# The sigmoid's lowering and limit, moved from VectorE to GpSimd in a quantised feed-forward layer

## What was changed

The lowering and limit of the sigmoid (L1998) leaves VectorE's program and becomes a program of GpSimd. A new semaphore, `sig_q`, tells VectorE that it is done. GpSimd had no work in this region.

```diff
     def gated(dve, link, m):
-        dve.wait_ge(g("sig_up"), m + 1)
-        s = b.sig[:, m % 2, :]
-        link(dve.tensor_scalar(s, s, -ROUND, 65535.0, ALU.add, ALU.min))
+        dve.wait_ge(g("sig_q"), m + 1)
         link(dve.scalar_tensor_tensor(gate[:, m, :], b.sig[:, m % 2, :], 1.0 / 65536.0, gate[:, m, :],
                                       ALU.mult, ALU.mult))
         g_done = dve.tensor_reduce(b.fmax[:, 0, m:m + 1], gate[:, m, :], X, ALU.max, apply_absolute_value=True)
...
         act.wait_ge(g("scales"), 2)
         for m in range(FC):
             raised(m, 3)
+
+    @block.gpsimd
+    def _(pool):
+        for m in range(FC):
+            pool.wait_ge(g("sig_up"), m + 1)
+            s = b.sig[:, m % 2, :]
+            pool.tensor_scalar(s, s, -ROUND, 65535.0, ALU.add, ALU.min).then_inc(g("sig_q"), 1)
```

## The computation

```python
def act_qdq(x):
    qmax = 2.0 ** (ACT_BITS - 1) - 1.0
    scale = jnp.maximum(jnp.max(jnp.abs(x)) / qmax, 1e-12)
    return jnp.clip(jnp.round(x / scale), -qmax - 1.0, qmax) * scale

def fixed_qdq_u16(x):
    scale = 1.0 / 65536.0
    return jnp.clip(jnp.round(x / scale), 0.0, 65535.0) * scale
...
up = act_qdq(x @ lpbq_dequant(w_up).T)
gate = act_qdq(x @ lpbq_dequant(w_gate).T)
sig = fixed_qdq_u16(jax.nn.sigmoid(gate))
gate = act_qdq(gate * sig)
o = act_qdq(gate * up)
return o @ lpbq_dequant(w_down).T
```

## Baseline

| | |
|---|---|
| median of 3 runs | 2351.05 us |
| profiled execution | 2352.02 us, span 2350.2 us |
| busy over the span | PE 80%, DVE 56%, ACT 41%, POOL 16% |
| first pass of the region, from ACT's first raising to the scale's first step | 909.19 to 957.36 us |
| of 917 to 951 us (34.00 us) | DVE busy 33.39, ACT 27.38, POOL 0, PE 0 |

### Profiler output for the unedited kernel

How to read it: one execution, slowest core, us unless ns; L and a number is a source line. 1 busy time by engine, 2 the same in 40 slices (tenths; PEclk the granted TensorE clock), 3 DMA queues, 4 the chain that set the end, 5 groups by cost and what they waited for, 6 DMA issues and landing times. The chain is left out here.

```text
span 2350.2 us, 34546 instructions
## 1 busy us (share of the span) xinstructions
PE 1889.3 (80%) x13155; PEld 1381.3 (59%) x13155; DVE 1318.0 (56%) x2826; ACT 952.4 (41%) x2591; POOL 384.2 (16%) x387
## 2 busy tenths in 40 slices
PE   6888878788888594069899899999988888885990
PEld 2555566676666341064678775677866666664560
DVE  6788844444445547843755614745536488467345
ACT  2122234332324247411755523737516833861332
POOL 0244410000000001024530001420020012003005
PEclk9999979898999797589999999999999899898995
DMA  5000055050310100021000000000020100002334
GB/s 183 1 0 1 0 212 212 2 208 5 144 70 1 41 1 0 0 73 47 2 2 18 1 1 1 2 1 2 1 63 24 51 20 34 2 1 68 100 106 119
DMA packets 66717, 106.77 MB, mean 45 GB/s; under 512 B 13792, under 2 KB 48823, under 8 KB 66551
## 3 DMA queue, kind: packets, MB, share of 16 engines
q1 hardware_dynamic: 63194, 96.04, 12.1%
q0 software_dynamic: 3072, 8.39, 1.2%
q10 hardware_dynamic: 288, 0.13, 0.0%
HBM read 52.20 MB, written 52.35 MB: 44 GB/s over the span
## 5 line engine op out<-in xcount | busy, mean ns | idle before, releaser
L587 ACT ACTIVATE second_P<-banks,second_most 128x120 f32<-128x120 f32 (+2 forms) x512 | 193.3, 418 | 32.1 <-DVE second_most L625 26.8
L625 DVE TENSOR_REDUCE second_most<-banks 128x2 f32<-128x256 f32 (+1 forms) x192 | 104.2, 585 | 51.0 <-PE banks L513 50.9
L609 POOL TENSOR_TENSOR second_P<-second_P,second_ri 128x256 f32<-128x256 f32 (+1 forms) x128 | 102.7, 828 | 183.4 <-DVE second_ri L630 183.3
L625 DVE TENSOR_REDUCE third_most<-banks 128x2 f32<-128x512 f32 x128 | 81.1, 685 | 90.6 <-PE banks L501 90.4
L587 ACT ACTIVATE third_P<-banks,third_most 128x256 f32<-128x256 f32 x256 | 118.4, 492 | 15.4 <-DVE third_most L625 15.4
L1774 POOL TENSOR_TENSOR sq_out<-S,q 128x512 f32<-128x512 f32 x64 | 90.6, 1422 | 182.9 <-ACT S L1756 182.9
L587 ACT ACTIVATION_READ_ACCUMULATOR second_P<-banks,second_most 128x1 f32 x512 | 118.1, 233 | 0.0
L501 PE MATMUL banks<-second_kT,second_qT 16*128 16x120 f32 (+2 forms) x1024 | 98.8, 321 | 1.3 <-issue 1.1
L1756 ACT ACTIVATE S<-work 128x512 f32<-128x512 f32 x64 | 40.4, 631 | 145.3 <-DVE work L1671 145.3
L1706 PE MATMUL banks<-work,minus_same_block 128*128 128x512 f32 x128 | 71.8, 645 | 32.2 <-DVE work L1663 32.2
L249 POOL TENSOR_TENSOR first_rstd<-first_mv,minus_half 128x2 f32<-128x2 f32 x32 | 22.5, 702 | 460.5 <-DVE first_mv L237 460.5
(11 more groups left out here) (463 smaller groups left out, 4676.7 us busy)
## 6 DMA issues: line engine op xcount, KB each, us to landing
rows<-zero_rows SPq DMA_DIRECT2D x4, 9728.0 KB, 30.0
xr<-rows SPq DMA_DIRECT2D x47, 128.0 KB, 2.1
rows<-yr SPq DMA_DIRECT2D x47, 128.0 KB, 1.7
first_mask_u<-in_mask SPq DMA_DIRECT2D x16, 240.0 KB, 2.9
first_maskT_u<-in_maskT SPq DMA_DIRECT2D x8, 480.0 KB, 6.1
xT_all<-in_xT SPq DMA_DIRECT2D x4, 512.0 KB, 7.1
x_all<-in_x SPq DMA_DIRECT2D x1, 2048.0 KB, 14.2
f<-in_w2f SPq DMA_DIRECT2D x2, 1024.0 KB, 8.8
```

The costliest lines, as they stand in the source:

```text
L587: act.activation(b.P[s][:, at_j, cols], ps[:, at_j, cols], ACT.Exp, bias=b.most[s][:, at_j, n * TILES + t:n * TILES + t + 1], accum_out=b. ...
L609: pool.tensor_tensor(exps, exps, b.ri[s][:, t, head:head + 2].unsqueeze(2) .to_broadcast([P, 2, cols.stop - cols.start]), ALU.mult).then_i ...
L625: dve.tensor_reduce(dst, src, X, ALU.max, negate=True).then_inc(g(L + "_mx", s), 1)
```

## Measured

Change in run time: +1.3%.

The changed kernel took 2383.45 us, the median of 5 runs (2381.37 to 2388.26), against 2351.05 us before (still the median with two more runs, 5 from 2349.21 to 2357.55): the ratio is 1.0134, 95% interval 1.0114 to 1.0155. It is 32.4 us slower.

A forecast was written before the change was run, and what follows sets the result against it. VectorE was taken to bound the first pass at 7.10 us a cycle, falling to 5.9 to 6.0, level with ScalarE. Terms -3.3 + 0.8 - 1.2 + 0.2 = -3.5 us took 2351.05 to 2347.5 us, range 2343 to 2353.

The forecast's parts named there:

- 3.5 us of gain: First pass, wholly on the path: the move to GpSimd shortens it by 3.5 us, the rest of the kernel unchanged.
- Which engine sets the pace: First pass: VectorE sets it, gate lowerings starting 7.10 us apart, while ScalarE idles 1.17 us before its tanh.
- that the pass lies on the path: First pass: its 3.5 us gain counts in full, since the second pass waits for the scale.
- the count of tiles that gain: First pass: not all six; three middle cycles gain about 1.1 us each, the last tile 1.22; the start loses 0.8.
- 4.5 us of relief: First pass: 3.3 us from the three middle cycles and 1.2 us from the last tile, before losses.
- Its sum: First pass: -3.3 + 0.8 - 1.2 + 0.2 = -3.5 us, for middle cycles, start, and last tile's gain and give-back.
- GpSimd's price: Moved sigmoid lowering and limit: about 2 us per tile on GpSimd, as a like operation took 1.98 us.
- What GpSimd's work does to VectorE: First pass: VectorE sheds 1.22 us per tile, its cycle falling from 7.10 to 5.88 us.
- a cycle of 6.55 us: First pass, smaller-gain case: VectorE's gate lowering holds GpSimd up 1.29 us per operation, shared by two cycles; gain near 1 us.
- The strongest other side: First pass: sharing SBUF with VectorE stretches GpSimd's operation to about 5 us; cycle 7.4 us, time 2357 us; no separate chance.

## Review

### Why the prediction was wrong

The kernel became 32.4 us slower, 2351.05 to 2383.45 us, where 3.5 us of gain was forecast. The main cause: the moved operation, an add and a min on 128 x 2048, takes 7.08 us on GpSimd, and VectorE's fast lowering of the next gate tile stands still until about its end, so that the tanh and raising on ScalarE, the operation on GpSimd and the end of VectorE's lowering come one after the other. From tanh to tanh a cycle grew from 7.1 to 12.2 us and the pass from 48.17 to 77.96 us. With a multiplication in place of the min the operation took 1.90 us and the pass 48.61 us: all but 0.4 us of the pass's loss hangs on the long operation.

Point by point:

- **Which engine sets the pace, and that the pass lies on the path: right, but the count of tiles that gain was too low.** VectorE's starts were 7.1 us apart, and the 29.8 us by which the pass grew are found in the total's 32.4. With the moved operation left out altogether the pass fell by 7.56 us, 1.26 us at each of the six tiles, and the time from 2352.55 to 2344.89 us; the forecast had counted 4.5 us of relief, in three cycles and the last tile. Its sum also gave back only 0.2 us at the last tile where its text says 0.8; with 0.8 it would have been -2.9 us, which changes nothing in the account.
- **GpSimd's price: wrong, and the step that failed first.** It was taken as about 2 us from an operation "of the same kind and size" that took 1.98 us. The size was the same, the pair of operators was not: add and multiplication there, add and min here. The trace before held the right row, an add and a min on a 128 x 2048 tile in a later stage, with 7.10 us each, 3.6 times the row that was used.
- **What GpSimd's work does to VectorE: wrong in direction.** The forecast counted 1.22 us off VectorE's cycle, priced no hold-up of VectorE, and took it that GpSimd might be the one held up, by 1.29 us, which made a cycle of 6.55 us and still a gain. In the trace GpSimd starts 0.49 us before VectorE's lowering in the steady cycles, and VectorE is the one that stands: 7.67 us for 1.29. As the next tanh waits for just this lowering, GpSimd's whole time stands between two tanhs. With the quick multiplication on GpSimd the lowering still took 2.49 us and the cycle 4.03 + 1.90 + 1.11 = 7.04 us, level with the 7.1 before, and the pass was 0.4 us longer, so the gain of 3.5 us would have failed even at the forecast price (ratio of the times 1.0017, interval 0.9999 to 1.0034).
- **The strongest other side: the right worry, sized too small.** It supposed that sharing SBUF stretches GpSimd's operation to 5 us, a cycle of 7.4 us and 2357 us. The operation was long by itself, not stretched, and the cycle was 12.2 us. Two terms were short: with 7.08 us for GpSimd that chain, which spreads ScalarE's 4.02, GpSimd's 7.08 and VectorE's 2.3, 2.3 and 1.3 us over two tiles, comes to about 8.5 us (an estimate from these rows), and the rest is VectorE's standing still.

Two experiments separate the standing still from mere waiting for a result. In the kernel before, with VectorE's work untouched and GpSimd doing six such operations on a tile that nobody read, the pass took 76.19 us and the kernel 2383.11 us, nearly the loss of the change without any wait for GpSimd's result. In the changed kernel, with the lowering turned into a form that also writes out a maximum (its scale left out), it ran at 2.29 us in the midst of GpSimd's 7.49 us, and the pass fell from 77.96 to 66.64 us. So the standing still accounts for at least 11.3 us of the pass's 29.8. The other 18.5 us remained without it, with the long operation still in the chain of results and each lowering 1.0 us slower; how they divide between the two wasn't measured.

The Trainium skill, "SBUF — State Buffer", section "Who interferes with whom", states that VectorE and GpSimd share a pair of SBUF ports, that whichever takes it first holds it for its whole instruction while the other is blocked, and that VectorE's two-port forms (those that use the shared pair beside its own) are concerned but not the form that writes out its accumulator. By that rule a lowering that comes second ends its own length, 1.29 us, after GpSimd; the traces agree but for 0.2 us (it ended 1.08 us after GpSimd's end, at 1.90 and at 7.08 us of GpSimd, and with the accumulator it took 2.29 us both alone and beside GpSimd). A product with two inputs that came second ended before GpSimd did, which is told below; there the measurement decides. The Trainium skill, "GPSIMD Engine Reference", section "Engine selection", calls elementwise add, multiplication and max with one input "roughly line-rate" on GpSimd. The add with multiplication agrees as far as these rows go (1.90 to 1.98 us, where VectorE's took 1.29); the max alone doesn't (5.37 us), and there the measurement decides. The add with min took 7.08 us.

### What to carry to other kernels

Before an operation is moved to GpSimd, look for a row of the profile with the same pair of operators on that engine, not only the same instruction name and size. Then look at what VectorE does at that moment: if it is a fast one-input operation that another engine waits for, as the lowering was here, count GpSimd's whole time into that chain, whether or not anybody reads GpSimd's result. The mark of it in this profile was a VectorE instruction whose length jumped from 1.29 to 7.67 us where its code hadn't changed.

### What the runs showed of the hardware that was not expected

- On GpSimd, over 128 x 2048 f32, add with multiplication took 1.90 to 1.98 us (one of them 2.18), a max alone 5.37 us, and add with min 7.08 to 7.11 us where nothing held it up. VectorE took 1.22 us for the same add with min. Why min and max are slow there wasn't tried.
- The hold-up works both ways. In the changed kernel the second of GpSimd's six operations took 9.18 us, 2.1 more than the 7.08 of most: VectorE's product with two inputs, 2.29 us, started at 923.93, as the first one ended. The next row, of the profile's answer on GpSimd's line, has the shortest, median and longest in ns:

```profile
L2062 POOL TENSOR_SCALAR sig<-sig x6: 7077/7077/9181, 916.8 to 974.9; 128x2048 f32<-128x2048 f32 x6
```

- VectorE's reduction to a maximum wasn't held up. With the lowering in its accumulator form, the reduction started at 941.82, 0.58 us into GpSimd's operation of 7.49 us, and took its usual 2.29 us.
- A product with two inputs isn't held quite like a lowering. In the kernel where GpSimd worked on a tile that nobody read, the one product that was held up took 6.47 us and ended at 918.24, while GpSimd's operation, started at 910.64 with 8.04 us, ended at about 918.7. A lowering ends 1.08 us after GpSimd, not before it. Why the product could end earlier wasn't tried.

```profile
910.51 1.23 DVE L1998 TENSOR_SCALAR sig<-sig 128x2048 f32<-128x2048 f32 x1 [2.55 <-ACT sig L2054]
910.64 15.20 POOL L2065 TENSOR_SCALAR spare<-spare 128x2048 f32<-128x2048 f32 x2 [8.05 <-ACT sig L2054]
911.77 6.47 DVE L1999 SCALAR_TENSOR_TENSOR gate<-sig,gate 128x2048 f32<-128x2048 f32 x1
```

The profile's answer on GpSimd's line in the same kernel, again with the shortest, median and longest in ns:

```profile
L2065 POOL TENSOR_SCALAR spare<-spare x6: 7077/7077/8040, 910.6 to 967.9; 128x2048 f32<-128x2048 f32 x6
```

GpSimd's 8.04 us are about 1.0 more than its 7.08, and VectorE's lowering of the sigmoid was at work for the first 1.1 us of them.
